# Tanh scored in its PSUM bank, first normalisation read from PSUM, second one on ScalarE, attention's scale and residual add on VectorE, maxima split on VectorE

**Trace summary.** The page is one execution under the profiler, slowest core; times in us unless marked ns, Lnnn a source line. Parts: engine busy times, 40 slices in busy tenths (PEclk is TensorE's granted clock), DMA queues, the critical chain, the costliest instruction groups (busy, mean ns, idle before and its releaser), DMA issues.

```text
span 1196.6 us, 29756 instructions
## 1 busy us (share of the span) xinstructions
PE 1053.4 (88%) x9760; PEld 748.1 (63%) x9760; DVE 957.4 (80%) x2725; ACT 654.8 (55%) x1450; POOL 622.2 (52%) x1004
## 2 busy tenths in 40 slices
PE   1758889899999999999999868999999999999992
PEld 1636677777777777777777534566666666666661
DVE  5759999999999999999999829966666666666662
ACT  0247777777777777777777733344444444444440
POOL 2437776776767766777777533333333333333331
PEclk9979999999999999999999969999999999999996
DMA  6211212221222222122121000000000000000000
GB/s 214 95 40 42 62 62 62 62 62 62 62 62 65 73 68 63 61 63 62 62 62 55 17 1 0 1 6 17 17 13 14 16 17 17 15 13 16 17 17 16
DMA packets 42697, 52.26 MB, mean 44 GB/s; under 512 B 12544, under 2 KB 33760, under 8 KB 42336
## 3 DMA queue, kind: packets, MB, share of 16 engines
q1 hardware_dynamic: 42592, 50.92, 13.8%
HBM read 44.21 MB, written 6.24 MB: 42 GB/s over the span
## 4 chain that ended last, share of the span: by engine, by line
PE 51%; DVE 27%; issue 11%; ACT 5%; DMA 2%; POOL 1%; SPq 0%; DVEq 0%; POOLq 0%; ACTq 0%
PE lat_b_ L893 8%; DVE xn L657 7%; PE tok_b L893 6%; PE max_b L893 6%; PE pool_b L893 6%; PE turn_b L893 6%; PE q_bank L893 5%; PE s_bank L893 5%; DVE row_max L693 4%; DVE q_b L668 4%; ACT q_a L432 3%; PE ctx_b L893 3%; PE turn_b L995 3%; PE ctx_b L983 2%; DVE res L810 1%
## 5 line engine op out<-in xcount | busy, mean ns | idle before, releaser
L412 POOL TENSOR_TENSOR q_b<-q_b,q_a 128x508 f16<-128x508 f32 x144 | 165.7, 1150 | 301.2 <-ACT q_a L541 301.2
L541 ACT ACTIVATE q_a<-q_b 128x508 f16<-128x508 f32 x144 | 90.2, 627 | 194.4 <-DVE q_b L798 192.8
L893 PE MATMUL max_b<-lat_a,q_a 128*127 128x127 f16 x768 | 81.3, 230 | 64.2 <-ACT q_a L432 63.5
L693 DVE TENSOR_REDUCE row_max<-max_b 127x4 f32<-127x508 f32 x192 | 130.2, 678 | 7.5 <-PE max_b L893 7.4
L452 ACT ACTIVATE probs<-s_bank,exp_scale 127x508 f32<-127x508 f32 x192 | 129.6, 675 | 5.6 <-PE s_bank L893 5.4
L668 DVE TENSOR_TENSOR q_b<-q_bank,q_a 64x508 f16<-64x508 f32 x192 | 128.2, 668 | 2.6 <-ACT q_a L432 2.6
L893 PE MATMUL tok_b<-w_tok_s,xT 96*128 96x192 f32 (+1 forms) x512 | 115.5, 352 | 15.7 <-DMA xT<-in_x_t 15.7
L893 PEld LDWEIGHTS max_b<-lat_a,q_a 128*127 128x127 f16 x768 | 68.8, 140 | 96.6 <-ACT q_a L432 94.7
L432 ACT ACTIVATE q_a<-q_bank 128x508 f16<-128x508 f32 x192 | 112.6, 587 | 4.3 <-PE q_bank L893 3.9
L657 DVE TENSOR_SCALAR xn<-res,mv,rstd 127x192 f32<-127x192 f32 x128 | 102.3, 799 | 14.3 <-POOL rstd L332 14.2
L893 PE MATMUL q_bank<-lat_a,head_hi 128*128 128x127 f16 x768 | 109.5, 223 | 1.2 <-DVE q_b L668 0.5
(11 more groups left out here) (178 smaller groups left out, 3071.2 us busy)
## 6 DMA issues: line engine op xcount, KB each, us to landing
wins<-in_x SPq DMA_DIRECT2D x64, 384.0 KB, 3.7
xT<-in_x_t SPq DMA_DIRECT2D x64, 192.0 KB, 3.4
out<-res SPq DMA_DIRECT2D x16, 381.0 KB
z2T<-in_w SPq DMA_DIRECT2D x2, 1728.0 KB, 9.2
score<-score SPq DMA_DIRECT2D x64, 1.0 KB
q_b<-max_hlT SPq DMA_DIRECT2D x64, 6.0 KB
z2T<-in_w SPq DMA_DIRECT2D x1, 864.0 KB, 5.4
stage<-in_head_res SPq DMA_DIRECT2D x1, 768.0 KB, 4.8
```

The costliest lines, as they stand in the source:

```text
L412: pool.tensor_tensor(inner_lo[:, half_, :], inner[:, half_, :], inner_hi[:, half_, :], ALU.subtract).then_inc(s["inner_lo_done"], 1)
L541: act.activation(inner_hi[:, half_, :], inner[:, half_, :], ACT.Copy).then_inc(s["inner_hi_done"], 1)
L693: dve.tensor_reduce(row_max[:, side, u * U:(u + 1) * U], max_bank[0:P, 0:UW].rearrange("p (h m) -> p h m", h=U), AX.X, ALU.max).then_inc(s ...
L893: return pe.matmul(out_, lhsT, rhs, start=start, stop=stop)
```

**Old kernel.**

- time, median of 3 runs: 1198.31 us (1196.72 to 1199.6)
- profiled execution, its own time: 1198.38 us
- span of the profile: 1196.6 us, mean granted TensorE clock 0.977
- busy over the span: PE, PEld, DVE, ACT, POOL: 88%, 63%, 80%, 55%, 52%
- busy in 350 to 500 us (first stage), of 150 us: PE, DVE, ACT, POOL: 136.99, 142.05, 109.95, 106.24 us
- granted clock in 350 to 500 us: 1.00

**Computes.**

```python
A = jnp.tanh(jnp.einsum('bst,dt->bsd', text_embeddings, W_w) + W_b + b)
scores = jnp.einsum('bsd,od->bso', A, V_w)[..., 0] + V_b[0]
...
sw = scores[:, idx]                      # windows of 4 tokens, stride 2
w = jax.nn.softmax(sw, axis=-1)
attended = jnp.einsum('bpl,bplt->bpt', w, text_embeddings[:, idx])
h = jnp.einsum('bpt,dt->bpd', attended, P_w) + P_b
...
latent = jnp.einsum('bnh,rh->bnr', _layernorm(h), basis_w)
scores = jnp.einsum('bnr,hrs,bms->bhnm', latent, head_mats, latent)
probs = jax.nn.softmax(scores / math.sqrt(float(r)), axis=-1)
v = jnp.einsum('bnh,oh->bno', _layernorm(h), value_w) + value_b
h = h + ctx                              # ctx: probs times v, by head
h = h + _L0_ffn_ref(_layernorm(h), ...)
```

**Modification.**

- Tanh writes back into its PSUM bank instead of the buffer `th`; the score's dot product reads the bank and writes to a new buffer `dot`. TensorE's next token product into the bank waits for the score instead of the tanh.
- The first normalisation (`bn_stats` and the subtract-and-scale to `xn`) reads `pool_bank` in PSUM instead of its copy `res` in SBUF.
- The high part of `z1` (fp16) moves from ScalarE to GpSimd, between `half` and the low part.
- The second normalisation moves from VectorE to ScalarE, as an activation with a scale and a bias (`shift2`, one more small GpSimd instruction).
- Attention's scale is written in place in PSUM, and its residual add moves from GpSimd to VectorE, behind maxima of unit 1.
- The split of the negated row maxima into high and low fp16 parts moves from GpSimd (three instructions) to VectorE (two), a step of VectorE's list around `lat_lo`.
- Four memsets of a VectorE step, `after_stats`, are dropped.

```diff
--- before.py
+++ after.py
...
@@ -316,7 +312,7 @@
             for m, (place, value) in enumerate((
                     (xT[KT:KT + 1, :, 1, :], 1.0), (pooled[:, :, D:D + 1], 1.0), (vals[:, :, :, HD:HV], 1.0),
                     (q_b[R:128, :, :], 0.0), (lat_b[R:128, :, :], 0.0), (lat_b[R:R + 2, :, :], SHIFT),
-                    (eps[:], 1e-5), (minus_half[:], -0.5), (zero[:], 0.0), (unshift[:], -1.0 / SHIFT))):
+                    (eps[:], 1e-5), (minus_half[:], -0.5))):
                 pool.memset(place, value).then_inc(s["consts"], 1)
                 pool.wait_ge(s["consts"], m + 1)
 
@@ -356,6 +352,10 @@
                     pool.tensor_tensor(half[:], wins[0:P, par, 0:2, :], wins[0:P, par, 2:4, :],
                                        ALU.add).then_inc(s["half_done"], 1)
                 if on(n3):
+                    pool.wait_ge(s["xn1"], n3 + 1)
+                    if later(n3, 2):
+                        pool.wait_ge(s["z1T_psum"], n3 - 1)
+                    pool.tensor_copy(z1[:, odd, 0:D], xn[:, 0, :]).then_inc(s["z1_hi"], 1)
                     norm_lo(n3, 0, odd, z1, s["z1_hi"], s["z1_done"])
                 if on(n2):
 
@@ -365,25 +365,12 @@
                     pool.tensor_tensor(pooled[:, par, 0:D], half[:, 0, :], half[:, 1, :],
                                        ALU.add).then_inc(s["pooled_done"], 1)
                 if on(n6):
-
-                    pool.wait_ge(s["att_done"], n6 + 1)
-                    pool.tensor_tensor(res[:, n6, :], res[:, n6, :], att[:, par, :],
-                                       ALU.add).then_inc(s["res_done"], 1)
-                if on(n6):
                     norm_scale(n6, 1, s["mv2"], s["vpe2"], s["rstd2"])
-                if on(n4):
-
-                    pool.wait_ge(s["max_done"], NU * (n4 + 1))
-                    pool.tensor_tensor(neg_max[:], row_max[:, par, :], unshift[0:P, :].to_broadcast([P, NH]),
-                                       ALU.mult).then_inc(s["neg_done"], 1)
-                    pool.wait_ge(s["neg_done"], n4 + 1)
-                    if later(n4, 2):
-                        pool.wait_ge(s["maxT_psum"], n4 - 1)
-                    pool.tensor_tensor(max_hl[:, par, 0:NH], neg_max[:], zero[0:P, :].to_broadcast([P, NH]),
-                                       ALU.add).then_inc(s["max_hi"], 1)
-                    pool.wait_ge(s["max_hi"], n4 + 1)
-                    pool.tensor_tensor(max_hl[:, par, NH:2 * NH], neg_max[:], max_hl[:, par, 0:NH],
-                                       ALU.subtract).then_inc(s["max_hl_done"], 1)
+                    pool.wait_ge(s["rstd2"], n6 + 1)
+                    if later(n6, 1):
+                        pool.wait_ge(s["xn2"], n6)
+                    pool.tensor_scalar(shift2[:], mv[:, 1, 0:1], rstd[:, 1, :], -1.0, ALU.mult,
+                                       ALU.mult).then_inc(s["shift2"], 1)
                 if on(n6):
                     norm_lo(n6, 1, par, z2, s["z2_hi"], s["z2_done"])
 
@@ -473,6 +460,11 @@
                     act.wait_ge(s["h_psum"], n3 + 1)
                     act.activation(res[:, n3, :], pool_bank[0:P, 0:D], ACT.Copy).then_inc(s["h_copied"], 1)
                 if on(n7):
+                    act.wait_ge(s["shift2"], n7 + 1)
+                    if later(n7, 1):
+                        act.wait_ge(s["z2_done"], n7)
+                    act.activation(xn[:, 1, :], res[:, n7, :], ACT.Identity, bias=shift2[:],
+                                   scale=rstd[:, 1, :]).then_inc(s["xn2"], 1)
                     norm_hi(n7, 1, odd, z2, s["xn2"], s["z2_hi"], s["z2T_psum"])
                 if on(n2):
                     act.wait_ge(s["win_d_done"], n2 + 1)
@@ -496,11 +488,7 @@
                                    ACT.Copy).then_inc(s["z2T_copied"], 1)
                 if on(n1):
                     act.wait_ge(s["tok_psum"], n1 + 1)
-                    if later(n1, 2):
-                        act.wait_ge(s["score_done"], n1 - 1)
-                    act.activation(th[:, odd, :], tok_bank[:, 0:2 * D], ACT.Tanh).then_inc(s["tanh_done"], 1)
-                if on(n3):
-                    norm_hi(n3, 0, odd, z1, s["xn1"], s["z1_hi"], s["z1T_psum"])
+                    act.activation(tok_bank[:, 0:2 * D], tok_bank[:, 0:2 * D], ACT.Tanh).then_inc(s["tanh_done"], 1)
                 query_hi(1, n4, par)
                 exps(0, n5, odd)
                 if on(n3):
@@ -639,24 +627,6 @@
                     dve.scalar_tensor_tensor(lo[:, tile, :], raw[:, tile, :], inverse[:, c:c + 1], hi[:, tile, :],
                                              ALU.mult, ALU.subtract).then_inc(s["ffn_lo"], 1)
 
-            def norm_stats(n, k, stats_done):
-
-                dve.memset(after_stats[:, k:k + 1], 0.0)
-                dve.bn_stats(stats[:, k, :], res[:, n, :]).then_inc(stats_done, 1)
-
-            def norm_mean(n, k, stats_done, mv_done):
-                dve.wait_ge(stats_done, n + 1)
-                dve.memset(after_stats[:, 2 + k:3 + k], 0.0)
-                dve.bn_aggr(mv[:, k, :], stats[:, k, :]).then_inc(mv_done, 1)
-
-            def normed(n, k, rstd_done, xn_done, split_done):
-                dve.wait_ge(rstd_done, n + 1)
-
-                if later(n, 1):
-                    dve.wait_ge(split_done, n)
-                dve.tensor_scalar(xn[:, k, :], res[:, n, :], mv[:, k, 0:1], rstd[:, k, :],
-                                  ALU.subtract, ALU.mult).then_inc(xn_done, 1)
-
             def step(it, par):
                 n1, n2, n3, n4, n5, n6, n7, n8 = (it - back for back in range(1, 9))
                 odd = 1 - par
@@ -680,7 +650,7 @@
                         dve.wait_ge(s["score_part"], n + 1)
                     cols = slice(c * D, (c + 1) * D)
                     dve.tensor_tensor_reduce(
-                        out=th[:, side, cols], in0=th[:, side, cols], in1=v_tok_s[:], scale=1.0,
+                        out=dot[:, c, :], in0=tok_bank[:, cols], in1=v_tok_s[:], scale=1.0,
                         scalar=vb_s[:, 0:1], op0=ALU.mult, op1=ALU.add,
                         accum_out=score[:, side, c:c + 1]).then_inc(s["score_part" if c == 0 else "score_done"], 1)
 
@@ -688,25 +658,31 @@
                     if not on(n):
                         return
                     dve.wait_ge(s["max_psum"], NU * n + u + 1)
-                    if u == 0 and later(n, 2):
-                        dve.wait_ge(s["neg_done"], n - 1)
                     dve.tensor_reduce(row_max[:, side, u * U:(u + 1) * U],
                                       max_bank[0:P, 0:UW].rearrange("p (h m) -> p h m", h=U),
                                       AX.X, ALU.max).then_inc(s["max_done"], 1)
 
                 maxima(2, n5, odd)
                 query_lo(2, n5, odd)
+                if on(n5):
+                    dve.wait_ge(s["max_done"], NU * (n5 + 1))
+                    if later(n5, 2):
+                        dve.wait_ge(s["maxT_psum"], n5 - 1)
+                    dve.tensor_scalar(max_hl[:, odd, 0:NH], row_max[:, odd, :], -1.0 / SHIFT, None,
+                                      ALU.mult).then_inc(s["max_hi"], 1)
                 if on(n4):
 
                     dve.wait_ge(s["lat_b_done"], n4 + 1)
                     dve.tensor_tensor(lat_a[R:128, par, :], lat_bank[R:128, 0:P], lat_a[R:128, par, :],
                                       ALU.subtract).then_inc(s["lat_lo"], 1)
+                if on(n5):
+                    dve.wait_ge(s["max_hi"], n5 + 1)
+                    dve.scalar_tensor_tensor(max_hl[:, odd, NH:2 * NH], row_max[:, odd, :], -1.0 / SHIFT,
+                                             max_hl[:, odd, 0:NH], ALU.mult, ALU.subtract).then_inc(s["max_hl_done"], 1)
                 if on(n2):
 
                     dve.wait_ge(s["shifted_in"], 16 * (n2 + 1))
                     dve.tensor_reduce(win_max[:], score[0:P, par, :], AX.X, ALU.max).then_inc(s["win_max_done"], 1)
-                if on(n7):
-                    normed(n7, 1, s["rstd2"], s["xn2"], s["z2_done"])
                 if on(n2):
 
                     dve.wait_ge(s["win_max_done"], n2 + 1)
@@ -714,13 +690,14 @@
                                       ALU.subtract).then_inc(s["win_d_done"], 1)
                 if on(n3):
                     dve.wait_ge(s["h_copied"], n3 + 1)
-                    norm_stats(n3, 0, s["stats1"])
+                    dve.bn_stats(stats[:, 0, :], pool_bank[0:P, 0:D]).then_inc(s["stats1"], 1)
                 if on(n2):
 
                     dve.wait_ge(s["win_exp"], n2 + 1)
                     dve.tensor_reduce(win_z[:], win_e[:], AX.X, ALU.add).then_inc(s["win_z_done"], 1)
                 if on(n3):
-                    norm_mean(n3, 0, s["stats1"], s["mv1"])
+                    dve.wait_ge(s["stats1"], n3 + 1)
+                    dve.bn_aggr(mv[:, 0, :], stats[:, 0, :]).then_inc(s["mv1"], 1)
                 if on(n2):
                     dve.wait_ge(s["win_z_done"], n2 + 1)
```

(43 more changed lines are left out.)

**Estimate beforehand.** The prediction took the GpSimd loop through the z1 transposes as the bound: 9.70 - 0.2 + 0.4 + 0.05 - 0.1 = 9.85 us a step, about 10 us more over 64 steps, so 1208 us, range 1184 to 1222.

**After the run.** Slower: a run takes 0.79% more time than it did.

| | before | changed |
|---|---|---|
| time, median of 4 runs each | 1197.51 us (1195.63 to 1199.6) | 1206.99 us (1206.41 to 1207.64) |
| ratio, 95% interval | | 1.0079 (1.006 to 1.0098) |
| profiled execution, its span | 1196.6 us | 1205.1 us |
| step, from 400 us on | 9.70 us | 9.91 us |
| busy in 350 to 500 us: PE, DVE, ACT, POOL | 136.99, 142.05, 109.95, 106.24 us | 134.73, 126.54, 111.42, 91.47 us |

The change makes the kernel 0.8% slower, though VectorE and GpSimd are each busy for about 15 us less of the 150 us. Of the 8.5 us in the span, 8.2 us have been lost before the feed-forward stage begins.

What follows compares the result with a forecast made beforehand.

Steps and rivals of the forecast that it cites:

- VectorE's first normalisation gets free, and its path gives back about 0.9 us a step: First stage: reading PSUM frees xn from GpSimd's window product and GpSimd's copy unblocks ScalarE, giving back about 0.9 us a step.
- VectorE has 0.5 us less to do in a step: VectorE, first stage: loses 0.37 us (second xn) and memsets, gains residual add and splits, about 0.7 us; net 0.5 us less.
- a loop over GpSimd stands 0.2 us behind: Window product, half, low part on GpSimd, then z1 transposes, with about 0.2 us slack; product's weights hang on unit 2's maxima.
- The copy costs 0.4 us: GpSimd's copy making z1's high part, put into the GpSimd loop, was estimated to add 0.4 us a step.
- 0.05 us from the splits ahead of the weights: Splits on VectorE ahead of the window weights were to add some 0.05 us a step to the GpSimd loop.
- 0.1 us back because the score reads less SBUF beside GpSimd: VectorE's score, reading less SBUF beside GpSimd, was perhaps to give the GpSimd loop back 0.1 us a step.
- The sum, 0.15 us a step and 10 us in all: GpSimd loop: 9.70 - 0.2 + 0.4 + 0.05 - 0.1 = 9.85 us, 0.15 us more a step, about 10 us over 64 steps.
- The path named for the other side: Cheap GpSimd copy, quicker neighbours, sooner window weights: VectorE's relief of 0.3 to 0.5 us counts each step, about 1175 us; faster 0.27.

**Why the prediction was right.**

The main cause of the measured 9.5 us is one instruction in one loop. GpSimd multiplies the windows, adds them (`half`) and makes the low part of z1; TensorE transposes z1 and goes on to the maxima of unit 2 and the products around them; ScalarE's high part of the second normalisation comes behind those; and GpSimd's low part of it, which waits for that high part, stands in GpSimd's list ahead of the next window product. In the kernel before this loop was 0.17 us shorter than its step of 9.70 us: the transposes of z1 started 0.23 us after the low part had ended, and 0.06 us after it where they wait for it. The change put z1's high part, a copy of 0.43 us with its gap, into the loop. With that copy alone given back to ScalarE the changed kernel takes 1177.98 us: the copy costs 29.0 us, and without it the change would have made the kernel 1.6% faster. With the copy alone in the kernel before it takes 1212.54 us.

Point by point:

- **VectorE's first normalisation gets free, and its path gives back about 0.9 us a step: right,** 0.81 us. It took 1.27 us before, and ended 0.12 us after GpSimd's window product; from PSUM it takes 0.46 us. The Trainium skill's page "SBUF — State Buffer" (section "Who interferes with whom") says that VectorE's `tensor_scalar` can take a port pair that it shares with GpSimd, as a lock for the whole instruction, and the Trainium skill's page "VectorE: DVE Perf Modes" (section "Why PSUM operands drop a tier") that an operand in PSUM rules out the mode in which an instruction uses both ports; the traces agree, 1.27 against 0.46 us.
- **VectorE has 0.5 us less to do in a step: the direction was right, the size too small.** Busy time per step fell by 0.83 us (142.05 us in 15.5 steps, 126.54 us in 15.1), for the two scores of a step also fell, from 0.66 to 0.40 us each. The sum did not use this term.
- **But this path is not the only one; a loop over GpSimd stands 0.2 us behind: right**, and this is what decided. With only this normalisation changed, the kernel took 1185.76 us and a step 9.54 us: 0.16 us of the 0.81 us counted. The rest became VectorE's wait for TensorE (0.80 us a step). One link was named wrongly: the window product does not hang on its weights, which were ready 0.64 us before it in both kernels, but on GpSimd's order, behind the second normalisation's low part. That way too leads over VectorE and ScalarE back to the maxima of unit 2 in the kernel before, so the loop's length came out all the same.
- **The copy costs 0.4 us: right,** 0.35 us and 0.08 us of gap up to the next instruction.
- **0.05 us from the splits ahead of the weights: right in size by luck, wrong in cause.** The piece grew by 0.07 us, but the chain of the changed kernel does not pass over the splits; it goes over ScalarE, where the second normalisation now stands between the copy of `pool_bank` and the high part. Taking it back to VectorE does not help, for there the splits stand ahead of it and cost more: the kernel took 1208.08 us.
- **0.1 us back because the score reads less SBUF beside GpSimd: right.** z1's low part fell from 0.67 to 0.55 us; with only the first normalisation changed it still took 0.66 us, so the fall is not that one's. With the score read from SBUF again the copy grew from 0.35 to 0.47 us and the kernel took 1212.99 us, 6 us more. The Trainium skill's page "SBUF — State Buffer" (section "Who interferes with whom") says that a VectorE instruction with both inputs in SBUF contends with a GpSimd instruction that reads SBUF; the runs agree, at 0.12 us for an instruction. GpSimd was slowed and not held until the score's end: that copy began 0.27 us before it and took 0.12 us longer.
- **The sum, 0.15 us a step and 10 us in all: total right, by luck in part.** With the measured terms it reads 0.43 + 0.07 - 0.12 - 0.17 = 0.21 us a step, where the prediction had 0.4 + 0.05 - 0.1 - 0.2 = 0.15; 0.21 us over 64 steps would be 13.4 us. The steps are not all alike, though. The 12th window product starts at 157.55 us before and at 155.49 us after: in the first steps, where VectorE also prepares weights, the change gains 2.1 us. From there to the 64th product (664.26 and 670.93 us) the changed kernel loses 8.7 us, not 52 x 0.21 = 10.9 us, because a few steps of the kernel before were longer than 9.70 us: one took 10.73 us, when GpSimd waited 0.92 us for the load of the windows. The last steps add 1.5 us. 8.7 - 2.1 + 1.5 = 8.1 us, which the 8.2 us up to the feed-forward stage show.

The path named for the other side (VectorE's relief counts in each step, 1175 us) needed the copy to be cheap. The copy was not, and with it off GpSimd the kernel came near that time, at 1177.98 us. Even there not all of the relief counted, for GpSimd's loop still set the step of 9.49 us.

Not run alone: attention's residual add and the splits on VectorE, and the dropped memsets. The shown chain passes over none of them; what each is worth stays open.

**What to carry to other kernels.**

In a pipeline whose engines run in program order, the step is the longest closed loop of waits, not the busiest engine: VectorE was busy for 11% less time here (126.54 against 142.05 us of 150) and the step grew. Before work is moved to an engine that is idle half the time, look where on that engine it lands: GpSimd's idle time stood ahead of the window product (2.60 us in one piece after the change), and the copy went behind it, between two links of a loop that had 0.17 us to spare. Follow each loop once around and write down its slack; it caps what relief elsewhere can give (0.16 of 0.81 us), and it is all that an addition gets for nothing.

**What the runs showed of the hardware.**

- ScalarE's `xn` of 127x192 with a bias and a scale from SBUF took 0.54 us, its plain fp16 copy of the same rows 0.36 us (changed kernel); VectorE's `xn` took 0.37 us from SBUF with GpSimd at rest and 0.46 us from PSUM.
- Contention of VectorE's score (two SBUF operands) with GpSimd was partial: GpSimd's copy went from 0.35 to 0.47 us while a score of 0.43 us overlapped it. The score itself took 0.65 us in the kernel before, where it began with 0.44 us of `half` still to run, and 0.43 us where it began with 0.22 us of `half` to run; from PSUM it took 0.41 us.
